# A graph layer's edge counts: windows of 5, 4 and 4 lists, three at a time in three PSUM banks

## The diff under test

The 64 lists of a block are cut in 15 windows of 5, 4, 4, ... and at last 4, 4, 4 lists, instead of 16 windows of 4. Windows are made, and their one-hots placed, three at a time (13 or 12 lists) instead of two at a time (8 lists), in three PSUM banks instead of two. The third bank is that of `emb_ps`, which now shares the bank of `uvT_ps`: the transposes of an end wait for the embedding of the end before. The rings of hots and of pairs are 2 and 3 deep instead of 3 and 4. VectorE's sums come 2 slots after an end's slot instead of 4, its embedding 9 instead of 10, residual 11 instead of 13, layer norm 13 instead of 16. `low_sum` lies in `uv`. The slots of the groups of gathered rows are laid out anew.

```diff
 GATHER_BLOCKS = 16
-FIRST_SLOT = 17
-SLOTS_A_GROUP = (79, 10)
+FIRST_SLOT = 16
+SLOTS_A_GROUP = (765, 100)
 LIST_N = 2
-LISTS_W = 4
+WINDOW_LISTS = (5, 4, 4) * 4 + (4, 4, 4)
 LIST_STEP = 32
...
 LAST_SOONER = 3
-HOT_WINDOWS = 2
-HOT_RING = 3
-PAIR_RING = 4
+HOT_WINDOWS = 3
+HOT_RING = 2
+PAIR_RING = 3
 SPAN = 7
...
     GT = -(-(GROUPS + 1) // QUARTERS) * QUARTERS * TILES
-    WN = LISTS_W * LIST_N
-    WT = LISTS_W
-    WB = P // WN
-    HT2 = HOT_WINDOWS * WT
+    LISTS_B = sum(WINDOW_LISTS)
+    WB = len(WINDOW_LISTS)
+    HT2 = max(sum(WINDOW_LISTS[i:i + HOT_WINDOWS]) for i in range(0, WB, HOT_WINDOWS))
     BATCHES = BD * WB // HOT_WINDOWS
-    LISTS_B = WB * WT
     SETS = -(-BLOCKS * LISTS_B // P)
...
     LKEYS = LIST_N * BLOCKS
-    KEYS = LISTS_W * LKEYS
     TAB = DSETS * P
     assert BG * LISTS_B % P == 0 and TAB >= BD * LISTS_B and LKEYS % 2 == 0 and LKEYS <= P
-    assert WB % HOT_WINDOWS == 0 and TILES % UNIT == 0
+    assert LISTS_B * LIST_N == P and max(WINDOW_LISTS) * LKEYS <= 512 and WB % HOT_WINDOWS == 0 and TILES % UNIT == 0
     ROW_CHUNKS = starts.shape[1]
...
             xb = sb2("xb", [P, 2, D], F32)
-            low_sum = sb2("low_sum", [P, D], F32)
             uv = sb2("uv", [P, 2, D], F32)
+            low_sum = uv[:, 0, :]
             uvT = sb2("uvT", [P, 2 * H, P], F32)
...
             grp_ps = ps2("grp_ps", [P, 512])
-            win_ps = ps2("win_ps", [P, 2, 512])
+            win_ps = ps2("win_ps", [P, HOT_WINDOWS, 512])
             g_ps = ps2("g_ps", [P, 2, 512])
             uvT_ps = ps2("uvT_ps", [P, 512])
-            emb_ps = ps2("emb_ps", [P, 512])
+            emb_ps = uvT_ps
...
             WINDOWS = BD * WB
+
+            def lists_of(u):
+                c, i = divmod(min(u, WINDOWS), WB)
+                return c * LISTS_B + sum(WINDOW_LISTS[:i])
+
+            def batch_lists(Q):
+                return lists_of(Q * HOT_WINDOWS), lists_of((Q + 1) * HOT_WINDOWS)
+
             PRODUCTS = (BD + 1) * WB
...
             ACC_AFTER = 3
-            SUMS_AFTER = 4
+            SUMS_AFTER = 2
+            CLEAR_AFTER = 6
+            EMBED_AFTER = 9
             slots = [FIRST_SLOT + g * SLOTS_A_GROUP[0] // SLOTS_A_GROUP[1] for g in range(GROUPS)]
-            slots = [slot + slot % HOT_WINDOWS for slot in slots]
+            slots = [slot + -slot % HOT_WINDOWS for slot in slots]
...
                 for g in range(GROUPS):
-                    if at <= slots[g] < at + SUMS_AFTER + 2:
-                        slots[g] = at + SUMS_AFTER + 2
+                    if at <= slots[g] < at + CLEAR_AFTER:
+                        slots[g] = at + CLEAR_AFTER + -(at + CLEAR_AFTER) % HOT_WINDOWS
                     if g >= 1:
...
             gathered_at = [gathered_from(b) for b in range(BG)]
-            assert not any(at <= slot < at + SUMS_AFTER + 2 for at in gathered_at for slot in slots)
+            assert not any(at <= slot < at + CLEAR_AFTER for at in gathered_at for slot in slots)
             assert not any(slot % HOT_WINDOWS for slot in slots)
...
                             act.wait_ge(s_lo, Q - PAIR_RING + 1)
-                        nc.scalar.copy(pairs[:, Q % PAIR_RING, :, :, :],
-                                       tab[:, :, Q * HT2:(Q + 1) * HT2].unsqueeze(3).to_broadcast([P, 2, HT2, 2])
+                        l0, l1 = batch_lists(Q)
+                        nc.scalar.copy(pairs[:, Q % PAIR_RING, :, 0:l1 - l0, :],
+                                       tab[:, :, l0:l1].unsqueeze(3).to_broadcast([P, 2, l1 - l0, 2])
                                        ).then_inc(s_pairs, 1)
...
                             act.wait_ge(s_dense, c - 1)
-                        nc.scalar.copy(counts[:, c % 2, :, i * WN:(i + 1) * WN],
-                                       win_ps[:, i % 2, 0:KEYS].rearrange("p (d s) -> p s d", s=BLOCKS)
+                        l0, l1 = lists_of(u) - c * LISTS_B, lists_of(u + 1) - c * LISTS_B
+                        nc.scalar.copy(counts[:, c % 2, :, l0 * LIST_N:l1 * LIST_N],
+                                       win_ps[:, u % HOT_WINDOWS, 0:(l1 - l0) * LKEYS].rearrange("p (d s) -> p s d", s=BLOCKS)
                                        ).then_inc(s_cnt, 1)
...
                         act.wait_ge(s_dense, b + 1)
-                        if b >= 1:
-                            act.wait_ge(s_whole, b)
-                        nc.scalar.activation(low_sum[:, :], g_ps[:, b % 2, D:HALVES * D], ACT.Copy,
+                        if n >= 1:
+                            act.wait_ge(s_uvT, n)
+                        nc.scalar.activation(low_sum, g_ps[:, b % 2, D:HALVES * D], ACT.Copy,
                                              scale=rs[:, at:at + 1]).then_inc(s_lowsum, 1)
...
                         act.wait_ge(s_emb, n + 1)
-                        read = sum(ends[end_of[0, b]][0] <= ends[n][0] + 10 for b in range(BG))
+                        read = sum(ends[end_of[0, b]][0] <= ends[n][0] + EMBED_AFTER for b in range(BG))
                         if read:
...
                         if u % HOT_WINDOWS == 0 and u < WINDOWS:
-                            for w in range(u, u + HOT_WINDOWS):
+                            for w in range(u, min(u + HOT_WINDOWS, WINDOWS)):
                                 keep_counts(w)
...
                             copy_uvT(n)
-                        for n in ends_due(u, 10):
+                        for n in ends_due(u, EMBED_AFTER):
                             row_norm(n)
-                        for n in ends_due(u, 13):
+                        for n in ends_due(u, EMBED_AFTER + 2):
                             row_std(n)
...
-                        i, Q = u % WB, u // HOT_WINDOWS
+                        Q = u // HOT_WINDOWS
                         if u % HOT_WINDOWS == 0:
                             pe.wait_ge(s_lo, Q + 1)
-                        if u >= 2:
-                            pe.wait_ge(s_cnt, u - 1)
-                        for t in range(WT):
-                            of = (u % HOT_WINDOWS) * WT + t
-                            last = nc.tensor.matmul(win_ps[:, i % 2, t * LKEYS:(t + 1) * LKEYS],
+                        if u >= HOT_WINDOWS:
+                            pe.wait_ge(s_cnt, u - HOT_WINDOWS + 1)
+                        for t in range(lists_of(u + 1) - lists_of(u)):
+                            of = lists_of(u) - batch_lists(Q)[0] + t
+                            last = nc.tensor.matmul(win_ps[:, u % HOT_WINDOWS, t * LKEYS:(t + 1) * LKEYS],
                                                     lo_hot[:, Q % HOT_RING, of, :],
...
                         if n >= 1:
-                            pe.wait_ge(s_uvc, n)
+                            pe.wait_ge(s_emb, n)
                         for i in range(2):
...
                         pe.wait_ge(s_uvc, n + 1)
-                        if n >= 1:
-                            pe.wait_ge(s_emb, n)
                         if n < TALLY:
...
                         if u % HOT_WINDOWS == 0 and u < WINDOWS:
-                            for w in range(u, u + HOT_WINDOWS):
+                            for w in range(u, min(u + HOT_WINDOWS, WINDOWS)):
                                 window(w)
...
                         cols, hots = ((LKEYS, key_hot), (P, lo_hot))[k]
+                        l0, l1 = batch_lists(Q)
+                        tiles = l1 - l0
                         last = nc.vector.tensor_tensor(
-                            hots[:, Q % HOT_RING, :, :].rearrange("p t (c two) -> p t c two", two=2),
+                            hots[:, Q % HOT_RING, 0:tiles, :].rearrange("p t (c two) -> p t c two", two=2),
                             iota_bps[:, 0:cols].rearrange("p (c two) -> p c two", two=2).unsqueeze(1)
-                            .to_broadcast([P, HT2, cols // 2, 2]),
-                            pairs[:, Q % PAIR_RING, k, :, :].unsqueeze(2).to_broadcast([P, HT2, cols // 2, 2]),
+                            .to_broadcast([P, tiles, cols // 2, 2]),
+                            pairs[:, Q % PAIR_RING, k, 0:tiles, :].unsqueeze(2).to_broadcast([P, tiles, cols // 2, 2]),
                             ALU.is_equal)
...
                             nc.vector.scalar_tensor_tensor(out=uv[:, 1, :], in0=g_ps[:, b % 2, 0:D],
-                                                           scalar=rs[:, at:at + 1], in1=low_sum[:, :],
+                                                           scalar=rs[:, at:at + 1], in1=low_sum,
                                                            op0=ALU.mult, op1=ALU.add).then_inc(s_whole, 1)
...
-                    for Q in range(2):
+                    for Q in range(HOT_RING):
                         place_hots(Q, 0)
...
                     for u in range(ALL):
-                        if u < WINDOWS and u // HOT_WINDOWS + 2 < BATCHES:
-                            Q, k = u // HOT_WINDOWS + 2, u % HOT_WINDOWS
-                            if k == 0 and u >= HOT_WINDOWS:
```

(27 more changed lines are left out.)

## What the kernel has to compute

```python
# x: (6250, 256) f32; src, dst: 200000 edges, sorted by dst; W1, W2: (256, 256); b: (256,)
def _L0_gnn_ref(feat, W1, W2, b, src, dst):
    n = feat.shape[0]
    ones = jnp.ones(src.shape[0], dtype=feat.dtype)
    out_deg = jnp.maximum(segment_sum(ones, src, n), 1.0)
    in_cnt = segment_sum(ones, dst, n)
    t1 = feat @ W1
    msg = t1[src] + feat[src] * feat[dst] @ W2
    msg = msg / (sqrt(out_deg[src]) * sqrt(out_deg[dst]))[:, None]
    agg = segment_sum(msg, dst, n)
    embed = where(in_cnt[:, None] > 0, t1 + agg, 0) + b
    embed = leaky_relu(embed, 0.01)
    return embed / maximum(norm(embed, axis=1), 1e-12)
out = layernorm(x + _L0_gnn_ref(x, W1, W2, b, src, dst))
```

## Where the time went without the edit

| what | us |
|---|---|
| time, median of 2 runs (948.4 to 949.75) | 949.08 |
| the profiled execution's own time | 949.39 |
| its span | 947.5 |
| TensorE matmul busy | 809.2 (85%) |
| VectorE busy | 737.3 (78%) |
| GpSimd busy | 618.4 (65%) |
| ScalarE busy | 502.9 (53%) |
| of TensorE: products, L948, x1617 | 441.3 |
| of TensorE: windows, L935, x2112 | 142.8 |
| of ScalarE: copies of the counts, L833, x528 | 230.6 |
| of VectorE: `key_hot` and `lo_hot`, L1058, x264 each | 148.0 and 179.5 |

### Its profile

The page is one execution under the profiler, slowest core; times in us unless marked ns, Lnnn a source line. Parts: engine busy times, 40 slices in busy tenths (PEclk is TensorE's granted clock), DMA queues, the critical chain, the costliest instruction groups (busy, mean ns, idle before and its releaser), DMA issues.

```text
span 947.5 us, 24477 instructions
## 1 busy us (share of the span) xinstructions
PE 809.2 (85%) x9362; PEld 670.6 (71%) x9362; DVE 737.3 (78%) x1645; ACT 502.9 (53%) x1404; POOL 618.4 (65%) x607
## 2 busy tenths in 40 slices
PE   3739875006899999999999999999999999999992
PEld 3739875005688878787788888888888888888871
DVE  9898896997577878878688787878777777787743
ACT  4938987974344544444444544454545445454430
POOL 3768994005777676767777777777767777777500
PEclk9879988556899999999999999999999999999995
DMA  9500000356566565656666665665566656565510
GB/s 311 165 11 2 3 1 1 124 199 196 158 171 166 160 177 154 181 154 182 171 176 174 176 175 166 175 174 173 167 173 173 173 163 186 165 177 161 156 31 16
DMA packets 62446, 137.77 MB, mean 145 GB/s; under 512 B 10646, under 2 KB 36308, under 8 KB 62324
## 3 DMA queue, kind: packets, MB, share of 16 engines
q0 software_dynamic: 34480, 105.55, 39.8%
q1 hardware_dynamic: 27844, 30.60, 9.7%
HBM read 120.07 MB, written 16.03 MB: 144 GB/s over the span
## 4 chain that ended last, share of the span: by engine, by line
PE 71%; DVE 9%; POOL 6%; issue 5%; ACT 4%; DMA 3%; DVEq 0%; POOLq 0%; SPq 0%; ACTq 0%
PE g_ps L948 37%; PE win_ps L935 9%; PE emb_ps L992 9%; PE grp_ps L918 8%; POOL words L288 2%; POOL hi_hotp L313 2%; PE uvT_ps L970 2%; PE step_ps L596 2%; PE hist_ps L596 2%; DMA y_rows<-y_parts,idx_tab 1%; DVE rest L458 1%; DVE stage L464 1%; POOL y_rows L800 1%; DMA xb<-in_x_dram 1%; ACT hi_hotp L494 1%
## 5 line engine op out<-in xcount | busy, mean ns | idle before, releaser
L800 POOL DMA_INDIRECT y_rows<-y_parts,idx_tab x520 | 498.6, 959 | 179.1 <-issue 137.7
L948 PE MATMUL g_ps<-yp,counts 128*128 128x512 f32 x1617 | 441.3, 409 | 0.0
L833 ACT CAST counts<-win_ps 128x392 fp32r<-128x392 f32 x528 | 230.6, 489 | 294.6 <-PE win_ps L935 290.9
L948 PEld LDWEIGHTS g_ps<-yp,counts 128*128 128x128 f32 x1617 | 286.7, 190 | 48.4
L1058 DVE TENSOR_TENSOR key_hot<-iota_w,pairs 128x784 bf16<-128x784 bf16 x264 | 148.0, 561 | 134.9 <-PE win_ps L935 133.0
L935 PE MATMUL win_ps<-key_hot,lo_hot 128*128 128x98 bf16 x2112 | 142.8, 210 | 60.1 <-DVE lo_hot L1058 57.7
L935 PEld LDWEIGHTS win_ps<-key_hot,lo_hot 128*128 128x128 bf16 x2112 | 110.8, 99 | 99.2 <-DVE lo_hot L1058 66.0
L1058 DVE TENSOR_TENSOR lo_hot<-iota_w,pairs 128x1024 bf16<-128x1024 bf16 x264 | 179.5, 680 | 0.0
L992 PE MATMUL emb_ps<-w_sb,uvT 128*128 128x256 f32 x392 | 98.0, 394 | 2.5 <-ACT uvT L860 2.5
L313 POOL TENSOR_TENSOR hi_hotp<-iota_half,hi 128x1600 bf16<-128x1600 bf16 x32 | 90.5, 2861 | 12.8 <-PE step_ps L596 12.8
L918 PEld LDWEIGHTS grp_ps<-hot,y_rows 128*128 128x128 bf16 x3120 | 86.5, 96 | 16.9 <-issue 8.6
(11 more groups left out here) (154 smaller groups left out, 781.2 us busy)
## 6 DMA issues: line engine op xcount, KB each, us to landing
y_rows<-y_parts,idx_tab POOLq DMA_INDIRECT x520
y_parts<-stage SPq DMA_DIRECT2D x7, 1152.0 KB, 4.6
xs<-in_x_dram SPq DMA_DIRECT2D x1, 6144.0 KB
xb<-in_x_dram SPq DMA_DIRECT2D x48, 128.0 KB
out_dram<-emb SPq DMA_DIRECT2D x48, 128.0 KB, 2.5
y_parts<-stage SPq DMA_DIRECT2D x1, 960.0 KB, 5.0
src_i<-in_src_t_dram SPq DMA_DIRECT2D x1, 784.0 KB, 4.5
w_sb<-in_L_gnn_W_dram SPq DMA_DIRECT2D x2, 256.0 KB, 8.6
```

Source lines behind the costliest of these rows:

```text
L800: nc.gpsimd.indirect_dma_start(out=y_rows[:, k % RING, t, :], out_offset=None, in_=y_dram[:, :], in_offset=bass.IndirectOffsetOnAxis(ap=id ...
L833: nc.scalar.copy(counts[:, c % 2, :, i * WN:(i + 1) * WN], win_ps[:, i % 2, 0:KEYS].rearrange("p (d s) -> p s d", s=BLOCKS)).then_inc(s_cn ...
L948: last = nc.tensor.matmul(g_ps[:, c % 2, :], counts[:, c % 2, s, :], yp[:, s, :], start=(s == 0), stop=(s == BLOCKS - 1))
```

## Measured

Change in run time: +6.0%.

The changed kernel took 1005.52 us (median; 1003.83 to 1007.2) against 949.08 us before: ratio 1.0598, 95% interval 1.0577 to 1.0619. It is slower by about 56 us. The profiled execution has a span of 1005.4 us.

What follows compares the result with a forecast made beforehand. The prediction took TensorE to bound the kernel where the change acts. Its terms, -9 - 2 - 1 + 4 + 2 = -6 us, gave 943 us, 8 times in 10 between 931 and 955 us.

Steps and rivals of the forecast that it cites:

- TensorE bounds the kernel, and what the other engines save is off the path: Middle stretch: waits are 99.9% TensorE work, so VectorE and ScalarE savings from 165 batches instead of 264 don't count.
- Fewer changes from windows to products save about 9 us: On TensorE, 99 changes from windows to products disappear, each worth about 0.08 to 0.10 us: about 9 us saved.
- Groups slightly farther apart save 2 us: Groups of gathered rows come slightly farther apart in units of a block, saving about 2 us of TensorE's waits.
- Three copies ahead of the uvT copy cost 4 us: The embedding's matmuls wait for uvT behind ScalarE's copies of counts: 0.1 to 0.15 us more in 33 blocks, 4 us lost.
- One slot less in the prelude gives 1 us: In the prelude, before the stage of products, one slot less was to save 1 us.
- The tail costs 2 us more: After all products, the last group of a gathered block ends the kernel, behind a reload of xb: 2 us added.
- The strongest way to the other side: the shared bank makes transposes wait for a late embedding, 967 us: At 49 ends, transposes wait for VectorE's previous embedding; if 0.5 us late each, 24 us come back: 967 us.

## Looking back

### Why the prediction was wrong

**The main cause.** The change ties VectorE to TensorE: with the ring of hots cut from three to two, VectorE places hots only when TensorE has made the windows of the same slot, where it was let through by those of the slots before. Whatever stands behind that wait in VectorE's program comes late, ScalarE stands for its result, and TensorE stands for ScalarE. In the kernel before, this one part alone made 1024.55 us of 949 us. In the changed kernel the tie is read from the trace: at one end VectorE waits 3.24 us for the windows, its residual is done 6.0 us later, ScalarE has stood 1.91 us at `std` for it, and TensorE then stands 2.30 us. TensorE's waits for uvT are 33.8 us in all, against 6.5 us; putting ScalarE's `std` behind the uvT copy took these to 8.4 us and the time from 1005.5 to 968.7 us. No run put a ring of three back into the changed kernel, so how much of its loss the tie makes there is not measured. The second cause is the layout of the groups of gathered rows, with gaps of 12 slots and then three of 6; allowing them one slot sooner behind a gathered end took the waits for rows from 18.0 to 4.4 us, those for uvT to 16.6 us, and the time to 966.1 us. With both edits it is 950.5 us. A part of the loss came by way of the clock: between the 99th product and the last the granted clock was 1.00 throughout before, and 0.50 for 23.9 us in the changed kernel, at waits of 1.5 to 3.0 us. TensorE was busy there for 642.2 us before, 653.0 us after, and 638.9 us with both edits, where the clock was 1.00 again.

Point by point:

- "TensorE bounds the kernel, and what the other engines save is off the path": right for the kernel before, wrong as a guide to the changed one. This is the step that failed: the sum had no term for a VectorE that comes late. VectorE could place hots before TensorE had made the windows of the slot, and the diff took that away in plain sight: `wait_ge(s_win, u)` became `wait_ge(s_win, u + HOT_WINDOWS)`. The prediction looked at how many batches of hots are made, not at when they may start. The path through `std` could be seen in the kernel before: at 344.56, 388.29 and 431.57 us TensorE waited 1.07, 1.68 and 1.23 us for uvT, each time behind a `std` at which ScalarE had stood 2.3 to 2.9 us. Busy time fell, 737.3 to 720.5 us on VectorE, while the time rose by 56 us.
- "Fewer changes from windows to products save about 9 us": the direction is right, the size too large. In the changed kernel nine products take 2.18 us and ten 2.40 us, thirteen windows 0.60 us; with six products in 1.46 us before, a product among windows costs (2.40 - 1.46) / 4 = 0.235 us, and the fixed part of a batch is 1.46 - 6 x 0.235 = 0.05 us. 99 batches fewer make 5 us by this estimate. With both edits TensorE was busy 3.2 us less than before from the 99th product to the last, both at full clock.
- "Groups slightly farther apart save 2 us": wrong. The mean distance in blocks did grow, but long gaps became common: most were of 8 slots before, with three of 14; then there are nine of 12 and one of 15, most with three of 6 behind them. The program lets GpSimd gather only seven units of two tiles ahead: its waits for TensorE to free rows grew from 36.1 to 106.7 us (from 265 us on), the longest from 3.7 to 12.6 us, and then it didn't catch up within three gaps of 6. By an estimate from these traces, gathering a group takes 8 x (0.95 + 0.30) = 10.0 us, and six slots 6 x 744.1 / 495 = 9.0 us. TensorE's waits for rows grew by 12.6 us instead of shrinking.
- "Three copies ahead of the uvT copy cost 4 us": the mechanism hardly showed. With `std` put behind the uvT copy, TensorE waited 0.18 to 0.20 us at seven ends where ScalarE had worked without a gap up to the uvT copy, 1.3 us in all. In the changed kernel, at a dense end where `std` was on time, the windows began at 507.63 us, the uvT copy ended at 510.03 us, 2.40 us later (forecast: 2.6), and TensorE went on to the weights without a gap in the chain. The long waits have another reason, the `std` ahead of the copies.
- "One slot less in the prelude gives 1 us": the first product began 0.5 us sooner, at 226.4 instead of 226.9 us. The changed kernel was 4.6 us ahead at its 99th product, at a clock of 1.00 from 230.4 us on, where before the clock was at 0.50 once more from 241.3 to 248.1 us.
- "The tail costs 2 us more": it cost 11.6 us. The last gathered end comes behind the last dense one and all products, and shares its bank. The chain at the end of the changed kernel:

```profile
971.12 4.46 DMA xb<-in_x_dram
...
982.62 3.79 PE uvT_ps L999 x8
...
986.44 0.50 DVE emb L1149
...
987.53 1.10 PE uvT_ps L979 x4
...
989.29 3.79 PE uvT_ps L999 x8
```

  Eight matmuls with the weights take 3.79 us here against 1.83 us in mid-stage, at a granted clock of 0.50 against 1.00, and two such passes stand in a row, the second's transposes behind the first's embedding; before there was one pass of this kind behind the reload of xb. With the shared bank alone the kernel before had a tail of 16.2 us; what the order of the last ends is worth no run took apart.
- "The strongest way to the other side: the shared bank makes transposes wait for a late embedding, 967 us": the right fear, VectorE late, with the wrong link. The shared bank alone on the kernel before measured 949.7 us, and in the changed kernel one transpose waited for an embedding, for 1.1 us. The range, 931 to 955 us, held no case with a late VectorE.

The sizes, from the two profiled executions, whose spans are 57.8 us apart: TensorE's idle time between the 99th product and the last grew by 42.2 us (5.9 to 48.1), 28 us of it waits for uvT and 13.5 us waits for rows; its busy time there by 10.8 us, with the falls of the clock; the tail by 11.6 us. The 99th product came 4.6 us sooner, and the time behind the last layer norm is 2.1 us shorter.

ScalarE didn't make a copy that was ready while an earlier instruction of its own waited. The Trainium skill, PSUM — Partial Sum Buffer, section "Engine vs sequencer instructions", states that the queues of ScalarE, VectorE and GpSimd are strict FIFO (first in, first out). The trace agrees: windows that TensorE began at 515.91 us were copied from 519.89 us on, right behind the `std` that ended the wait.

### What to carry to other kernels

When a change makes batches larger and pays for the space with a shallower ring, ask which batch each producer may start on, before adding up what it saves: an engine may be off the critical path only because it can run ahead. Then follow every in-order engine past the wait and list what stands behind it. Work that is spread by slots should be looked at gap by gap, not by its mean distance: behind a short ring of gathers, what one long gap loses was not made up in the short ones here.

### What the runs showed that was not expected

Letting groups come one slot sooner behind a gathered end gave back 39 us of 1005 us, about as much as mending the order on ScalarE, for two reasons that one run shows together: the rows came in time, and 1.2 us of TensorE work that must be done anyway fell between the late engines and the wait for them. Short waits can cost more than their length: at waits of 1.5 to 3.0 us the granted clock fell to 0.50 in seven places, and TensorE's busy time between the 99th product and the last grew by 10.8 us for as many products. And the ring of two alone, with windows in pairs, cost more (75 us on the kernel before) than the whole change did (56 us). Perhaps larger batches and sums in the second slot soften the tie; no run shows which.
